# Level 1 of a transformer stack: its sixteen layer runs as one pipeline over all eight chains

**Profile.** One profiled execution on the slowest core, in us unless ns is written; L12 is line 12 of the kernel. 1 busy time (PEld: TensorE's weight loads), 2 busy tenths in 40 slices (PEclk: granted clock), 3 DMA queues, 4 the chain that ended last, 5 costly groups with the idle time before them and its releaser, 6 DMA issues.

```text
span 4871.6 us, 95405 instructions
## 1 busy us (share of the span) xinstructions
PE 4326.8 (89%) x36517; PEld 2507.1 (51%) x36517; DVE 2404.9 (49%) x6528; ACT 2319.8 (48%) x7413; POOL 534.2 (11%) x623
## 2 busy tenths in 40 slices
PE   7888998989989989997899888998899888998896
PEld 4444774454454454456554454454554454454592
DVE  5555225536546546545453555436563555436423
ACT  4566434444444444442454546445554546445342
POOL 0111430001001001005210001100020001100150
PEclk9999999999999999999999999999999999999897
DMA  5000550000000000006300000000000000000172
GB/s 202 12 11 11 152 154 18 12 8 26 14 8 26 14 8 16 9 3 177 92 15 14 10 6 10 24 15 1 6 25 15 10 6 10 10 2 1 57 228 74
DMA packets 107774, 183.75 MB, mean 38 GB/s; under 512 B 13344, under 2 KB 69408, under 8 KB 107200
## 3 DMA queue, kind: packets, MB, share of 16 engines
q1 hardware_dynamic: 92544, 147.51, 10.0%
q0 software_dynamic: 13632, 28.04, 1.6%
q10 hardware_dynamic: 1152, 2.10, 0.1%
HBM read 126.36 MB, written 51.23 MB: 36 GB/s over the span
## 4 chain that ended last, share of the span: by engine, by line
PE 68%; DVE 15%; ACT 9%; issue 4%; DMA 2%; POOL 1%; SPq 0%; DVEq 0%; POOLq 0%; ACTq 0%
PE bank L727 6%; PE bank L886 6%; PE bank L760 4%; PE bank L1225 3%; PE bank L748 3%; PE bank L1336 3%; PE bank L1325 3%; PE bank L903 3%; PE bank L1207 3%; PE bank L734 3%; PE bank L807 3%; PE bank L1040 3%; PE bank L1024 3%; DVE rowmax L2030 3%; PE bank L872 2%
## 5 line engine op out<-in xcount | busy, mean ns | idle before, releaser
L1567 ACT ACTIVATE work<-bank,rowmax 128x128 f32<-128x128 f32 x2048 | 717.5, 390 | 202.6 <-DVE rowmax L2030 202.6
L727 PE MATMUL bank<-mask_causal,identb 128*128 128x512 bf16 x2103 | 566.6, 393 | 27.6 <-DVE qd L1872 8.7
L1567 ACT ACTIVATION_READ_ACCUMULATOR work<-bank,rowmax 128x1 f32 x2048 | 472.0, 230 | 0.0
L2030 DVE TENSOR_REDUCE rowmax<-bank 128x4 f32<-128x512 f32 (+1 forms) x640 | 348.9, 579 | 232.6 <-PE bank L886 229.2
L1910 DVE TENSOR_REDUCE rowmax<-bank 128x4 f32<-128x308 f32 (+1 forms) x512 | 275.5, 580 | 309.7 <-PE bank L1029 164.5
L903 PE MATMUL bank<-ident,work 128*128 128x128 f32 x2048 | 315.3, 282 | 88.6 <-DVE probsT L2096 79.7
L1501 ACT ACTIVATE probsT<-bank 77x512 f32<-77x512 f32 (+1 forms) x512 | 276.6, 591 | 240.0 <-PE bank L1059 240.0
L727 PEld LDWEIGHTS bank<-mask_causal,identb 128*128 128x128 bf16 x2103 | 199.7, 101 | 270.3 <-issue 94.4
L1441 ACT ACTIVATE part<-bank,eps 128x512 f32<-128x512 f32 x232 | 157.7, 680 | 373.3 <-PE bank L760 372.7
L903 PEld LDWEIGHTS bank<-ident,work 128*128 128x128 f32 x2048 | 238.5, 143 | 186.4 <-DVE probsT L2096 124.4
L886 PE MATMUL bank<-km,q 32*128 32x512 f32 (+1 forms) x1280 | 308.0, 557 | 0.0
(11 more groups left out here) (357 smaller groups left out, 7903.5 us busy)
## 6 DMA issues: line engine op xcount, KB each, us to landing
slot<-in_w_L_ffn SPq DMA_DIRECT2D x78, 578.0 KB
slot<-in_w_stream SPq DMA_DIRECT2D x41, 512.0 KB
expert_rows<-slot SPq DMA_DIRECT2D x36, 516.0 KB, 6.1
slot<-in_w_L_ffn SPq DMA_DIRECT2D x39, 450.0 KB
qd<-expert_rows SPq DMA_DIRECT2D x117, 129.0 KB
back<-pair_rows SPq DMA_DIRECT2D x24, 512.0 KB, 5.3
slot<-in_w_stream SPq DMA_DIRECT2D x16, 256.0 KB
pair_rows<-qd,dest POOLq DMA_INDIRECT x234
```

Source lines behind the costliest of these rows:

```text
L727: nc.tensor.matmul(b[:], identb[:], mask["causal"][:].unsqueeze(1).to_broadcast([P, 4, P]), start=True, stop=True)
L1567: ins = nc.scalar.activation(out, raw, ACT.Exp, bias=top, accum_out=expsum[t % 2][:, 4 * r + j:4 * r + j + 1])
L2030: V.tensor_reduce(m[:, 4 * r:4 * r + J], banks.where(("scores", n, c, s, r))[:, 0:J * nk] .rearrange("p (j k) -> p j k", j=J), AX_X, ALU.m ...
```

**Starting point.**

| | before |
|---|---|
| median of three runs | 4881.33 us |
| the profiled execution, its own time | 4873.97 us |
| its span | 4871.6 us |
| TensorE (PE) busy | 4326.8 us, 89% |
| VectorE (DVE) busy | 2404.9 us, 49% |
| ScalarE (ACT) busy | 2319.8 us, 48% |
| GpSimd (POOL) busy | 534.2 us, 11% |
| granted TensorE clock, mean | 0.964 |
| chain that ended last, by engine | PE 68%, DVE 15%, ACT 9%, issue 4%, DMA 2% |

**Reference program.**

```python
# DEPTH = 4 layers, 8 heads of 16 features: 4 local, 4 linear; batch 32, 128 tokens, 128 features
x = layer_norm(x + L0_ffn(x))                        # mixture of experts of level 0
y = x
for i in range(DEPTH):
    h = layer_norm(y, ln1_g[i], ln1_b[i])
    q, k, v = heads(h @ Wq[i]), heads(h @ Wk[i]), heads(h @ Wv[i])
    lo = causal_softmax_attention(q[:, :4], k[:, :4], v[:, :4])
    # linear heads: softmax(q), elu(k) + 1; the second 64 tokens see the sums of the first 64
    go = causal_linear_attn(q[:, 4:], k[:, 4:], v[:, 4:])
    y = y + concat(lo, go) @ Wo[i] + bo[i]
    h = layer_norm(y, ln2_g[i], ln2_b[i])
    y = y + gelu(h @ W1[i] + b1[i]) @ W2[i] + b2[i]   # 128 -> 512 -> 128
x = layer_norm(x + y)
x = layer_norm(x + L1_xattn(x, ctx))
```

**Modification.** The four layers of level 1 are taken out of the groups. The four groups first pass the combine and its norm; then one stage, `layers`, runs all 32 visits (a visit is one chain in one layer) in ticks of one item, four chains taking turns, with no gap between the score items of two visits. The norms, projections, heads and the MLP of a visit are placed in fixed ticks ahead of and behind its items (`visit_due`), and so between the items of other chains. `warm` is left only in the ticks ahead of the first item and behind the last. The output weights and biases are centred ahead of time (VectorE does it during level 0, through a buffer in HBM), so that the norms need no centring matmul. A weight piece serves two groups in place of one. The four groups' rows from the experts are fetched one after the other. Each layer's table of functions for gelu is loaded once for each visit, in place of once for both chains. Then the groups go on with the cross-attention as before.

```diff
--- before.py
+++ after.py
...
+    for g in range(0, GROUPS, 2):
         for i in range(DEPTH):
-            piece(f"L1_{i}", g, [("proj", (tagged(f"L1_{i}", g), c)) for c in range(CHAINS)])
-            piece(f"L1_{i}_mlp", g, [("proj", (tagged(f"L1_{i}_mlp", g), c)) for c in range(CHAINS)])
+            for part in (f"L1_{i}", f"L1_{i}_mlp"):
+                piece(part, g, [("proj", (tagged(part, h), c)) for h in (g, g + 1) for c in range(CHAINS)])
...
+    if part == "mixed":
+        e = combine("L0_combine", X)
+        e = norm("L0_ffn_ln", "u", e, X)
+    elif part == 0:
         e = mha("L0_attn", X, ("x_loaded", ""), X, "u", mask="causal", rope=True)
         e = norm("L0_attn_ln", "u", e, X)
         e = xattn("L0_xattn", e)
         e = norm("L0_xattn_ln", "u", e, X, centred=True)
         route("L0_route", "L0_ffn", X, e, on="logits")
     elif part == 1:
-        e = combine("L0_combine", X)
-        e = norm("L0_ffn_ln", "u", e, X)
-        for i in range(DEPTH):
-            n = f"L1_{i}"
-            y = X if i == 0 else "y"
-            e = norm(n + "_ln1", y, e, "hn", g=n + "_ln1", centred=i == 0)
-            e = mha(n, "hn", e, y, "y", D=16, mask="causal", linear=True, bo=n + "_bo")
-            e = norm(n + "_ln2", "y", e, "hn", g=n + "_ln2")
-            last = i == DEPTH - 1
-            e = mlp(n + "_mlp", "hn", e, "y", "u" if last else "y", [X] if last else [],
-                    W1=n + "_W1", b1=n + "_b1", W2=n + "_W2", b2=n + "_b2")
-        e = norm("L1_attn_ln", "u", e, X)
-        e = mha("L1_xattn", X, e, X, "u", nk=CTX_LEN, kv=ctx, kv_after=("ctx_loaded", "1"))
+        e = mha("L1_xattn", X, ("normed", "L1_attn_ln"), X, "u", nk=CTX_LEN, kv=ctx, kv_after=("ctx_loaded", "1"))
...
+LANES = 2 * CHAINS
+VISITS = [(LANES // CHAINS * turn + lane // CHAINS, lane % CHAINS, i)
+          for turn in range(GROUPS * CHAINS // LANES) for i in range(DEPTH) for lane in range(LANES)]
+
+
+def visit_item(n):
+
+    if 0 <= n < PER * len(VISITS):
+        g, c, i = VISITS[n // PER]
+        return tagged(f"L1_{i}", g), c, n % PER
+    return None
+
+
+def visit_due(n, offset):
+
+    v, rest = divmod(n - offset, PER)
+    return VISITS[v] if rest == 0 and 0 <= v < len(VISITS) else None
+
+
+FIRST_TICK, LAST_TICK = -6, PER * (len(VISITS) - 1) + 13
...
+                             "item_scores": (0, 1), "item_turned": (2,), "item_out": (3,), "layer": (4, 5, 6, 7)})
...
+        centred_biases += [f"L1_{i}_{b}" for i in range(DEPTH) for b in ("bo", "b2")]
...
 # TensorE
+                def layers(st, second, then):
+                    drain(second)
+                    ...
...
+                    def up(g, c, i):
+                        n = tagged(f"L1_{i}_mlp", g)
+                        if g % 2 == 0 and c == 0:
+                            arrived(n)
+                        pe.wait_ge(*have("normed", (tagged(f"L1_{i}_ln2", g), c)))
+                        for m in range(4):
+                            b = bank(("hid_raw", n, c, m), ("hid", (n, c, m)), "layer")
+                            nc.tensor.matmul(b[:, 0:TOK], layer_weight(i, g, "W1")[:, m * P:(m + 1) * P], B["u"][c][:],
+                                             start=True, stop=True).then_inc(*made("hid_raw", (n, c, m)))
+
+                    def down(g, c, i):
+                        n = tagged(f"L1_{i}_mlp", g)
+                        b = bank(("proj", n, c), ("acc_taken" if i == DEPTH - 1 else "residual", (n, c)), "layer")
+                        for m in range(4):
+                            pe.wait_ge(*have("hid", (n, c, m)))
+                            ins = nc.tensor.matmul(b[:, 0:TOK], layer_weight(i, g, "W2")[:, m * P:(m + 1) * P], hid[c][:, m, :],
+                                                   start=(m == 0), stop=(m == 3))
+                        ins.then_inc(*made("proj", (n, c)))
+
+                    for t in range(FIRST_TICK, LAST_TICK + 1):
+                        quiet = t < 0 or t >= PER * len(VISITS) + 2
+                        if visit_due(t, 6):
+                            output(*visit_due(t, 6))
+                        if visit_item(t):
+                            scores(*visit_item(t))
+                        if visit_item(t - 2):
+                            turn_spread(t - 2, *visit_item(t - 2))
+                            attend(t - 2, *visit_item(t - 2))
+                        if visit_due(t, -5):
+                            g, c, i = visit_due(t, -5)
+                            variance_of(tagged(f"L1_{i}_ln1", g), c)
+                        if visit_due(t, 7):
+                            g, c, i = visit_due(t, 7)
+                            variance_of(tagged(f"L1_{i}_ln2", g), c)
+                        if visit_item(t - 1):
+                            turn(t - 1, *visit_item(t - 1))
+                        if visit_due(t, -4):
+                            queries_and_keys(*visit_due(t, -4))
+                        if visit_due(t, 8):
+                            up(*visit_due(t, 8))
+                        if visit_due(t, 9):
+                            down(*visit_due(t, 9))
+                        if visit_due(t, -3):
+                            global_features(*visit_due(t, -3))
+                        if visit_due(t, -2):
+                            values(*visit_due(t, -2))
+                        if visit_due(t, -1):
+                            global_heads(*visit_due(t, -1))
+                        if visit_due(t, 13) and visit_due(t, 13)[2] == DEPTH - 1:
+                            g, c, i = visit_due(t, 13)
+                            variance_of(tagged("L1_attn_ln", g), c)
+                        if quiet:
+                            warm(6, "item_scores")
...
 # ScalarE
+                    def gelus(g, c, i):
+                        n = tagged(f"L1_{i}_mlp", g)
+                        tables(special[ACT.Gelu])
+                        for m in range(4):
+                            act.wait_ge(*have("hid_raw", (n, c, m)))
+                            nc.scalar.activation(hid[c][:, m, :], banks.where(("hid_raw", n, c, m))[:, 0:TOK], ACT.Gelu,
+                                                 bias=W(f"L1_{i}_b1")[:, m:m + 1]).then_inc(*made("hid", (n, c, m)))
+                        tables(common)
...
+                    for t in range(FIRST_TICK, LAST_TICK + 1):
+                        if visit_item(t - 2):
+                            take_spread(t - 2, *visit_item(t - 2))
+                        if visit_item(t):
+                            soften(t, *visit_item(t))
+                        if visit_due(t, -4):
+                            mask_keys(*visit_due(t, -4))
+                        if visit_due(t, 8):
+                            gelus(*visit_due(t, 8))
+                        if visit_due(t, -6):
+                            g, c, i = visit_due(t, -6)
+                            squares(layer_input(g, c, i), layer_input_made(g, c, i), tagged(f"L1_{i}_ln1", g), c)
+                        if visit_due(t, 12) and visit_due(t, 12)[2] == DEPTH - 1:
+                            g, c, i = visit_due(t, 12)
+                            squares(B[f"x{g}"][c][:], ("residual", (tagged(f"L1_{i}_mlp", g), c)), tagged("L1_attn_ln", g), c)
+                        if visit_due(t, -2):
+                            values(*visit_due(t, -2))
+                            global_exps(*visit_due(t, -2))
+                        if visit_due(t, 6):
+                            g, c, i = visit_due(t, 6)
+                            squares(stream_of[g, c], ("residual", (tagged(f"L1_{i}", g), c)), tagged(f"L1_{i}_ln2", g), c)
+                        if visit_due(t, -5):
+                            g, c, i = visit_due(t, -5)
+                            deviation(tagged(f"L1_{i}_ln1", g), c)
+                        if visit_due(t, 7):
+                            g, c, i = visit_due(t, 7)
+                            deviation(tagged(f"L1_{i}_ln2", g), c)
+                        if visit_due(t, 13) and visit_due(t, 13)[2] == DEPTH - 1:
+                            g, c, i = visit_due(t, 13)
+                            deviation(tagged("L1_attn_ln", g), c)
+                        if visit_due(t, -1):
+                            take_global(*visit_due(t, -1))
...
 # VectorE, in the attention of level 0
+                    def centre_outs(i):
+                        w = outs[i % 2].rearrange("p (m d) -> p m d", d=P)
+                        mean = lcol[0][:, 0:OUT_COLS // P]
+                        dve.wait_ge(*have(f"outs_loaded{i % 2}", i))
+                        link(V.tensor_reduce(mean, w, AX_X, ALU.add))
+                        link(V.tensor_scalar(mean, mean, 1.0 / P, None, ALU.mult))
+                        V.tensor_tensor(w, w, mean.unsqueeze(2).to_broadcast([P, OUT_COLS // P, P]), ALU.subtract
+                                        ).then_inc(*made("outs_centred", i))
+
                     for t in range(GROUP + 2):
```

(126 more changed lines are left out.)

246 lines of the change are left out of this document (233 added, 13 removed).

**Forecast.** TensorE, partly busy with filler, was taken to bound level 1's layers: 32 x 27 = 864 us plus about 40 is 904 against 1110, 206 less; 4881 - 206 + 20 = 4695 us, range 4640 to 4775 us.

**After the run.** Run time went down by 4.7%.

The kernel after takes 4650.8 us (median of nine runs, 4634.6 to 4667.1), and the kernel before, in runs on the same chips, 4878.5 us. The ratio is 0.9528, with a 95% interval from 0.9507 to 0.9549. The prediction was 4695 us in a range of 4640 to 4775 us. The two profiled executions have spans of 4871.6 and 4645.5 us, 226.1 us apart.

The account below looks back on a forecast made before the run.

Parts of the forecast that it names:

- The bound: Level 1 layers: TensorE without filler and centring is busy 45.9 us per layer of two chains, 23.0 us per visit.
- 27 us: Level 1 pipeline: estimated time per visit, between 23 of TensorE alone and 34.7 before; 32 visits make 864 us.
- filling and draining: Level 1 pipeline: about 40 us to fill and drain it, added to 864 us to make 904 us.
- 16 x 69.36 = 1110 us: Level 1's 16 old layers, counted from one gelu's closing table load to the next; 904 us replaces them, 206 us less.
- gave back 20 us: Outside the pipeline: four combines in a row, centring output weights during level 0 and longer load order may cost 20 us.
- 15.9 us of filler: Old level 1 layers: mask filler matmuls, 13.5 + 2.4 us of TensorE per layer, subtracted from its 66.04 us busy time.
- 4.2 us of centring: Old level 1 layers: centring matmuls, 4.2 us of TensorE per layer, subtracted from its 66.04 us busy time.
- The way to the other side: Level 1 pipeline without filler: clock at 1.2 GHz for half, visits average 35 us, kernel 4950 us; chance of slower 0.06.

**Why the prediction was right, and which of its reasons weren't.**

**The main cause.** Between the same two events, from the first square of the entering stream to the last residual addition, the layers of level 1 took 1166.4 us before and 868.6 after, 298 less. The waits in one chain's norms, heads and MLP are now filled with the score items and the projections of other chains: one chain's layer takes 26.0 us in place of 34.7, and the pipeline fills and drains once in place of four times. With the same new work, but four ticks without score items put into each visit, a visit takes 30.9 us, and the kernel 4793.6 us in place of 4650.8. That puts 143 of the 228 us on the missing gap, of which at most some 20 are a lower clock (0.98 as the mean). The other 85 us weren't separated further: visits overlap even with the gap, and part of it may be the leaner work (VectorE is busy 17.9 us per visit in place of 19.5, and TensorE has neither filler nor centring).

**The bound was right.** The prediction took TensorE's busy time without filler and centring, 45.9 us per layer, as 23.0 us per visit, and 27 us as what would be reached between 23.0 and 34.7. Measured are 24.7 us of busy TensorE in 26.0 us. It was 1.0 us per visit too high, 33 us over 32 visits, and 2 us too high for filling and draining (868.6 - 831 = 38 us, against 40): on its own count 35 of the 44 us by which the predicted time is too long. TensorE waits about 1.3 us of each visit, for PSUM banks ahead of the MLP. When filler was put back, 1.2 of its 2.9 us of busy time went into these waits and 1.6 to 1.7 us were paid, with TensorE busy 855.3 of 857.4 us. So TensorE sets the pace of the pipeline but for these 1.3 us.

**Two sizes were wrong and nearly cancelled, which was luck.** The prediction counted the old layers as 16 x 69.36 = 1110 us. One such interval from gelu to gelu holds no filling and draining, for which the sum charged only the new pipeline; by equal boundaries the old layers took 1166.4 us, so the gain there was 57 us larger than its count allowed. And it gave back 20 us for everything outside the layers, where 72 came back: 17.1 in level 0, 55.5 in the combines, norms, cross-attentions and routings of level 1, 1.1 in its experts, and 2.0 less behind them.

**How the sum was told was misleading.** It subtracted 15.9 us of filler and 4.2 us of centring per layer, as if those had been time. As far as the runs show, they weren't. With the filler alone left out of the old kernel, a stretch from the end of an MLP to the next heads took 18.15 us against 18.07 at the full clock, and the kernel became 100 us slower (4972.9 us), with the clock down for about half of a layer. With the centring matmuls alone left out it took 4887.1 us, no faster. So part of TensorE's 95% in the old layer was waiting in disguise; what filler cost among the old scores at the full clock, no run shows. The subtraction gives what the pipeline may reach at best, and only the new order lets it be reached.

**The way to the other side was real, but of the old order.** The prediction's rival had the clock fall to 1.2 GHz for half of the pipeline once the filler is gone. In the old order that is what happened without filler: 0.76 as the mean of one layer, which took 78.9 us in place of 69.4. In the pipeline the granted clock is 1.00 over 805 us with no filler, where no single wait of TensorE is longer than 0.8 us. A lower clock did cost time, but behind the pipeline.

**The 20 us given back** were too few, and their causes are others than those named. Level 0 became 17.1 us longer. Of these, 9 to 13 us are one wait for the load of the weights to be centred, 7.32 us of VectorE, and the low clock beside it: with the centring one group later level 0 took 685.0 us, against 698.2 in the kernel after and 694.3 to 695.0 in three more runs with the same level 0. Another 4 us lie ahead of ScalarE's first table load, which starts at 24.6 us in place of 20.7. The four combines in a row, which the prediction named, take 70.4 us up to the first square; before, they took about 55 (an estimate: 23.5 for the first group, and for the other three what the stretches between two groups' layers, 86.3, 82.4 and 83.4 us, have above the 73.6 behind the last group). That is 15 us. The largest part the prediction didn't have: the last norms, cross-attentions and routings took 334.2 us, against 4 x 73.6 = 294.5 if the last group's stretch before stands for all four (an estimate). TensorE waits about as long in them as before (34 us against 4 x 8.0 = 32) and is busy 300.2 us in place of 4 x 65.6 = 262.6, at a mean clock of 0.83 in place of 0.97. So nearly all of these 40 us are the lower clock; in four more runs this stretch took 317 to 341 us as its clock went from 0.89 to 0.81. Why the clock is lower there, no run isolates.

**What to carry to other kernels.**

Where an engine's busy time holds filler, don't read its share as a limit, and don't expect the filler's time back: ask what the engine would wait for without it. Take the busy time without filler as the bound of a new order, and look for independent work (other chains, other layers) to put into those waits, which also holds the clock. Measure a stage before and after between the same two events: an interval from one layer to the next leaves out filling and draining, and here that hid 57 us of gain and as much loss beside it. Ask also what the work that is left standing alone does to the clock. A preparation moved into an earlier stage should be placed behind the load that it needs, not at the first free tick: here 9 to 13 us hung on one load issued behind the zeroing stores.

**What the runs showed of the hardware.**

- One wait of 2.98 us of TensorE was followed by the clock at 1.2 GHz for some 37 us, with TensorE busy 2.5 to 3.0 of every 3 us. The layer in which it stands took 78.9 us against 69.4, far more than the wait itself.
- The same work took 317 to 341 us as the clock that it was granted went from 0.89 to 0.81. This is the stretch behind the pipeline (last norms, four cross-attentions and routings), in which the kernel after had 334.2 us at 0.83. The same stretch in the four experiments with the pipeline: filler in two of four ticks, filler in each, the empty ticks, the late centring.

```profile
1692.92:2010.07 317.15, 282.05 (x4351) 192.37 (x4349) 121.69 (x438) 129.69 (x324) 50.04 (x74) 0.89 0.05 14
1685.17:2011.04 325.87, 291.70 (x4351) 198.80 (x4349) 121.84 (x437) 129.70 (x323) 50.01 (x74) 0.86 0.05 14
1779.65:2113.20 333.55, 300.27 (x4341) 205.65 (x4339) 121.23 (x437) 129.25 (x321) 50.16 (x74) 0.83 0.05 13
1623.47:1964.96 341.49, 308.36 (x4351) 211.99 (x4349) 122.36 (x439) 129.71 (x324) 50.04 (x74) 0.81 0.04 13
```

  TensorE's busy time rises by 26.3 us from the first to the last, and the time in which it waits stays at 33 to 35 us. In the kernel before, this work of the last group had 0.97. So a stage that an edit doesn't touch can differ by several us between runs: the run with the late centring gained 13 us in level 0 and lost 7 here.
- A table load of ScalarE took 1.28 us, and the first gelu began 1.30 us after the load's start. With 32 pairs of loads in place of 16, ScalarE is busy only 1.1 us more per visit (17.4 against 16.3). The Trainium skill, "ScalarE: Activation LUTs", "What ACT_TABLE_LOAD costs", gives about 1283 ns for the load, which agrees, and a drain of about 1380 ns beside it, 2.66 us for a switch. This trace shows no such drain: load, gelu and the closing load follow each other without a gap.

```profile
1592.64 1.28 ACT L1619 ACT_TABLE_LOAD   x1
1593.94 2.42 ACT L1867 ACTIVATE work<-bank,small 128x512 f32<-128x512 f32 x4
1596.38 1.28 ACT L1619 ACT_TABLE_LOAD   x1
1597.67 0.63 ACT L1841 ACTIVATE sq<-x 128x512 f32<-128x512 f32 x1
```
